# Regrouping DMAs split anew between two queues, and a load moved one place back, in a recommender kernel

## The chip, the cores and the metric

The kernel runs on one core of one Trainium2 chip. A time is the device time of one execution in microseconds (us). The trace is one profiled execution of the kernel, whose span goes from the first to the last instruction. The engines are TensorE (PE; PEld is its weight load), VectorE (DVE), ScalarE (ACT), GpSimd (POOL) and SyncE (SP). SP, ACT and POOL each have a queue of their own, from which they issue DMAs in the order written.

## The reference, cut to what matters

For each of 512 queries there is a history of 50 rows of 256 numbers. Two things are computed from it: an attention by a small network (scores from query, history row, their difference and their product), and a four-head attention with the same mask. Both are mixed by one last layer with a layer norm.

```python
act_in = concatenate([qe, history, qe - history, qe * history], axis=-1)
h = prelu(act_in @ W1.T + b1, a1)
h = prelu(h @ W2.T + b2, a2)
scores = where(mask, (h @ W3.T + b3)[..., 0], neg_inf)
interest = einsum('bs,bsd->bd', softmax(scores), history)
# q, k, v of 4 heads from query and history; k and v need history @ Wk.T, history @ Wv.T
mha = (softmax(where(mask, q k / sqrt(HD), neg_inf)) v) @ out_w.T + out_b
z = concatenate([interest, mha], axis=-1) @ Wo.T + bo
out = prelu(layernorm(z) * ln_w + ln_b, ao)
```

## The kernel before, in words

The work goes in 26 sets (NS) of 20 queries, the last of 12. One set passes through these stations:

- **load** (L229 to L235, issued at L233 by SP): 1 MB of history goes into one of six buffers of `hist` (RING). The load of set n waits until `pool_rows` of set n-6 has read that buffer (`pool_done`).
- **flip** (L741, VectorE): two transposes in blocks of 32x32 write `flip`, one of two buffers. The buffer must have been emptied by the regrouping of two sets before.
- **shuffle** (L218 to L225, issued at L224): 16 DMAs of 64 KB each carry block rows of `flip` to other partitions, into `hT`, one of three buffers. They are the "regrouping DMAs" of this document. Number x of them moves block x % 4 to partitions 32*(x//4) and on. Each queue takes a range of x: SP 0 to 8, ACT 9 to 11, POOL 12 to 15, set by `FROM_SP, FROM_ACT = 9, 12` (L59). Each queue first waits for the flips of its set, and for the second layer three sets before, which frees the buffer of `hT`.
- **times_query** (L750, VectorE): two multiplications by the query; they wait until all 16 regrouping DMAs have landed.
- **first_layer, scores_of, pool_rows, logits_of, second_layer, turn_pooled, turn_p** (PE). In step n, PE does the first layer and logits and second layer of set n, scores of set n-1, and pool_rows of set n-2.
- VectorE's add (L758) and first prelu (L765) stand between the first and second layer; the mask (L770) and ScalarE's exponential follow.

VectorE's step n is, in this order: flips of set n+2, first multiplication of set n+1, add and prelu of set n, mask of set n-1, second multiplication of set n+1. ScalarE's step n begins with spreading the query of set n+2 and with its share of the shuffle of that set.

Every six sets or so a block of up to 120 queries is finished (BLOCKS): in steps 8, 14, 20 and 24, PE also does `block_values` and `block_mix`, and VectorE and GpSimd the layer norm; GpSimd's stream has `root` and the store to the output for them, behind its share of a shuffle.

SP's queue has a written order. The loads of sets 0 to 3, the weights and the shuffles of sets 0 to 2 come first, then loads 4 and 5. From there on a shuffle of set n is followed by the load of set n+3:

```python
for n in range(3, NS):
    shuffle(sp, n, 0, FROM_SP, shuffled)
    if n + RING - 3 < NS:
        load(n + RING - 3)
```

What stands behind a waiting instruction in a queue waits with it.

Of the kernel before, what the change touches and what calls it, by code (L numbers as in the profile page):

```python
# [20 lines left out]
def at_least(engine, semaphore, count):  # L21

    if count <= 0:
        return
    engine.wait_ge(semaphore, count)


def rec_kernel(nc, mask, query, history, w1_t, wq_t, wk, wv_t, out_w, wo_t, columns, rows, out):
# [17 lines left out]
    NS = NF + 1  # L46
# [3 lines left out]
    RING = 6  # L50
# [5 lines left out]
    R_LAST = B - BLOCKS[NB][0] * GB  # L56
    WARM_UP = 24
    STAY_WARM = 5
    FROM_SP, FROM_ACT = 9, 12  # L59
    LOGITS, FIRST, SECOND, SOFT, HEADS = 0, 2, 4, 6, 7  # L60
    KQ_BANKS = ((0, 1), (7, 5), (4, 3), (0, 1))
    QBK = 6
# [6 lines left out]
    with ExitStack() as ctx:  # L69
# [3 lines left out]
        def sem(name):  # L73
            return ctx.enter_context(nc.semaphore(name))
# [121 lines left out]
        shuffled = [sem(f"shuffled{k}") for k in range(3)]  # L196
# [21 lines left out]
        def shuffle(engine, n, first, last, landed):  # L218

            engine.wait_ge(flipped, J * (n + 1))  # L220
            at_least(engine, layer2, n - 2)
            for x in range(first, last):
                i, j = x % K, x // K
                engine.dma_start(hT[j * T:(j + 1) * T, n % 3, i, :, :, :, :].rearrange("p c j g t -> p (c j g t)"),  # L224
                                 flip[i * T:(i + 1) * T, n % 2, j, :]).then_inc(landed[n % 3], 16)  # L225

        @block.sync
        def _(sp):
            def load(n):  # L229
                parts, step_ = (P, E) if n < NF else (E_LAST * SJ, E_LAST)  # L230
                at_least(sp, pool_done, n - RING + 1)
                base = history[n * GB, 0:1, 0:1]
                sp.dma_start(hist[0:parts, n % RING, :, :, :].rearrange("p g j d -> p g (j d)"),  # L233
                             bass.AP(base.tensor, base.offset, [[J * D, parts], [step_ * S * D, G], [1, J * D]])
                             ).then_inc(ld_hist[n % RING], 16)  # L235

            def load_weight(dst, src, signal):
                sp.dma_start(dst, src.rearrange("(t p) d -> p t d", p=P)).then_inc(signal, 16)  # L238

            for r in range(2):  # L240
                load_weight(query_n[:, 2 * r:2 * r + 2, :], query[r * B // 2:(r + 1) * B // 2, :], ld_query[r])
            load(0)
            load_weight(wqT[:, :, :], wq_t, ld_wq)
            load_weight(wk_n[:, :, :], wk, ld_wk)
            load(1)
            shuffle(sp, 0, 0, FROM_SP, shuffled)
            load(2)
            shuffle(sp, 1, 0, FROM_SP, shuffled)
            load(3)
            shuffle(sp, 2, 0, FROM_SP, shuffled)  # L250
            load_weight(outw_n[:, :, :], out_w, ld_late)
            load_weight(woT[:, :, :], wo_t, ld_late)
            load_weight(wvT[:, :, :], wv_t, ld_late)
            for n in range(4, RING):
                load(n)
            for n in range(3, NS):
                shuffle(sp, n, 0, FROM_SP, shuffled)
                if n + RING - 3 < NS:
                    load(n + RING - 3)

            sp.wait_ge(y_ready, NB + 1)
            sp.dma_start(out[B - R_LAST:B, :], y[0:R_LAST, :]).then_inc(last_stored, 16)

            sp.wait_ge(stored, 16 * NB)
            sp.wait_ge(last_stored, 16)
# [327 lines left out]
        def _(act):  # L593
# [21 lines left out]
            def keep_rows():  # L615
                act.wait_ge(rows_turned, 1)
                act.activation(to_row[:, :], bank[HEADS][0:GB, 0:P], ACT.Copy, scale=BIG).then_inc(rows_kept, 1)
                act.activation(to_row_last[:, :], bank[HEADS][0:B_LAST, P:2 * P], ACT.Copy, scale=BIG
                               ).then_inc(rows_kept, 1)
                act.copy(not_row[:, :], bank[HEADS][0:E, 2 * P:3 * P]).then_inc(rows_kept, 1)  # L620
                act.copy(not_row_last[:, :], bank[HEADS][0:E_LAST, 3 * P:4 * P]).then_inc(rows_kept, 1)
# [10 lines left out]
            def spread_query(n):  # L632


                e_n = per_set(n)
                at_least(act, qhT_ready, C * (n - 1))
                pieces = [(e, i, max(e * SJ, i * T), min((e + 1) * SJ, (i + 1) * T))
                          for e in range(e_n) for i in range(K) if max(e * SJ, i * T) < min((e + 1) * SJ, (i + 1) * T)]
                for e, i, r0, r1 in pieces:
                    ins = act.copy(view(qn, ((n % 2) * C * K + i) * G * T + r0 - i * T,  # L640
                                        [(K * G * T, C), (T, G), (1, r1 - r0)]),
                                   view(qT, n * GB + e, [(B, C), (e_n, G), (0, r1 - r0)]))
                ins.then_inc(qn_ready, 1)

            def activate2(n):

                w = per_set(n) * SJ
                if n == 0:
                    act.wait_ge(signs, 6)
                act.wait_ge(layer2, n + 1)  # L650
                at_least(act, scores, n)
                act.activation(view(h2, 0, [(P, G * J), (1, w)]), bank_view(SECOND, 0, [(512, J), (P, G), (1, w)]),  # L652
                               ACT.Relu, bias=b2_s[:, :], scale=side_of[:, 0:1]).then_inc(h2_ready, 1)

            def take_exp(n):
                w = J * per_set(n) * SJ
                act.wait_ge(masked, n + 1)
                at_least(act, p_turned, n)
                act.activation(log_p[:, 0:w], log_t[:, 0:w], ACT.Exp, bias=small[:, n % 2:n % 2 + 1], scale=-1.0,  # L659
                               accum_out=small[:, 2 + n % 2:3 + n % 2]).then_inc(exped, 1)  # L660

            def place_p(n):
                rows_ = per_set(n) * SJ
                act.wait_ge(p_turned, n + 1)
                act.copy(p_w[0:rows_, :, :, :].rearrange("p j g m -> p (j g m)"), bank[SOFT][0:rows_, 0:D]  # L665
                         ).then_inc(p_placed, 1)

            def take_pooled(n):
                act.wait_ge(pool_done, n + 1)
                act.wait_ge(recips, n + 1)  # L670
                act.activation(pooled[:, :], bank[SOFT][:, D:2 * D], ACT.Copy,  # L671
                               scale=small[:, 4 + n % 2:5 + n % 2]).then_inc(pooled_kept, 1)
# [11 lines left out]
            def take_values(t, src, rows_):  # L684
                act.wait_ge(v_done, t + 1)
                for et in range(C):
                    ins = act.activation(vT[:, et, 0:rows_], src[:, et * P:et * P + rows_], ACT.Identity,
                                         bias=inb_c[:, 2 * C + et:2 * C + et + 1])
                ins.then_inc(v_ready, 1)

            def step(n):
                here = lambda back: 0 <= n - back < NS
                if here(-2):
                    spread_query(n + 2)
                    shuffle(act, n + 2, FROM_SP, FROM_ACT, shuffled)
                if n == 0:
                    keep_rows()
                for t in range(NB):
                    if n == BLOCKS[t][1] + 2:
                        take_values(t, bank[HEADS][:, D:2 * D], (BLOCKS[t][1] - BLOCKS[t][0]) * GB)  # L700
                if here(2):
                    take_pooled(n - 2)
                if here(1):
                    take_exp(n - 1)
                if n == 3:
                    act.wait_ge(mix_done, 1)
                    act.copy(w_mix[:, :, :].rearrange("p c e -> p (c e)"), bank[HEADS][:, :]).then_inc(mix_kept, 1)
                if here(0):
                    activate2(n)
                if here(2):  # L710
                    take_heads(n - 2)
                if here(1):
                    place_p(n - 1)
# [2 lines left out]
            act.wait_ge(query_kept, 2)  # L716
            act.wait_ge(cleared, 8)
            spread_query(0)
            shuffle(act, 0, FROM_SP, FROM_ACT, shuffled)
            act.wait_ge(signs, 4)  # L720
            keep_q(0)
            keep_q(1)
            keep_heads(0)
            keep_heads(1)
            spread_query(1)
            shuffle(act, 1, FROM_SP, FROM_ACT, shuffled)
            keep_heads(2)
            keep_heads(3)
            for n in range(NS + 2):
                step(n)  # L730
# [273 lines left out]
```

## Time and profile before

| | us |
|---|---|
| median of 3 runs | 320.94 (317.86 to 322.9) |
| the profiled execution, its own time | 320.02 |
| its span | 318.0 |
| mean granted clock of TensorE | 0.914 |
| PE busy | 261.8 (82%) |
| VectorE busy | 190.7 (60%) |
| ScalarE busy | 123.1 (39%) |
| GpSimd busy | 65.2 (21%) |
| DMA queue of SP | 44.35 MB, 49.9% of 16 engines |
| DMA queue of GpSimd | 7.67 MB, 9.7% |
| DMA queue of ScalarE | 5.52 MB, 7.1% |

Busy time is a share of the whole span, over stretches with different limits. Issuing a DMA does not count as busy on SP and ACT, but does on POOL. DMA shares are the time that packets took, as a share of 16 engines' span, so they hold queueing inside the engines too.

### The profile page before, as it was taken

What the parts mean: (1) busy time and instruction counts of PE and PEld (TensorE: products, weight loads), DVE (VectorE), ACT (ScalarE), POOL (GpSimd) and SP (SyncE); (2) the same over time, 40 slices, a digit from 0 to 9 for tenths busy, and PEclk for the clock granted to TensorE, in tenths of its full rate; (3) what the DMA queues carried; (4) which work ended last, traced back from release to release, by engine and by line L of the source; (5) the groups of instructions that cost most, each with busy time, mean ns of one, the idle gap of its engine ahead of it and who ended that gap; (6) DMA issues with size and microseconds to landing.
All of it is one profiled execution on the core that took longest, in us unless ns stands there. A gap on an engine that the chain in (4) does not pass through costs nothing.

```text
span 318.0 us, 5599 instructions
## 1 busy us (share of the span) xinstructions
PE 261.8 (82%) x1956; PEld 113.5 (36%) x1956; DVE 190.7 (60%) x321; ACT 123.1 (39%) x417; POOL 65.2 (21%) x146
## 2 busy tenths in 40 slices
PE   8696992898986997949949989598599894999860
PEld 7522231353332443414313434233234341344440
DVE  1799644764838719855477199662882976543320
ACT  2463340433544424514524445244442451332410
POOL 8422202211221111312202203122022230200000
PEclk9799697699997999987989999989799997899995
DMA  7987999657797685894974868959658494400000
GB/s 205 346 241 210 253 304 287 153 186 194 188 253 198 178 210 141 241 269 94 253 218 100 229 203 234 277 105 276 188 170 243 134 218 125 132 3 0 13 0 9
DMA packets 36081, 57.89 MB, mean 182 GB/s; under 512 B 9000, under 2 KB 11136, under 8 KB 36054
## 3 DMA queue, kind: packets, MB, share of 16 engines
q1 hardware_dynamic: 26991, 44.35, 49.9%
q0 software_dynamic: 3600, 7.67, 9.7%
q10 hardware_dynamic: 5462, 5.52, 7.1%
q8 instruction: 15, 0.25, 0.4%
q14 instruction: 13, 0.10, 0.1%
HBM read 29.72 MB, written 0.52 MB: 95 GB/s over the span
## 4 chain that ended last, share of the span: by engine, by line
PE 34%; SPq 24%; DMA 21%; DVE 12%; issue 6%; DVEq 0%; POOLq 0%; ACT 0%; POOL 0%; ACTq 0%
PE psum L333 30%; SPq L224 21%; DMA hT<-flip 17%; DVE qhT L750 5%; DMA hist<-in_history_dram 4%; DVE h L765 3%; DVE h L758 2%; PE psum L423 2%; SPq L233 2%; DVE flip L741 1%; PE psum L398 1%; SPq L238 1%; DVE query_n L895 0%; DVE w_n L901 0%; DVE w_n L899 0%
## 5 line engine op out<-in xcount | busy, mean ns | idle before, releaser
L750 DVE TENSOR_TENSOR qhT<-hT,qn 128x1024 f32<-128x1024 f32 x52 | 63.1, 1216 | 72.6 <-DMA hT<-flip 70.6
L224 POOL DMA_DIRECT2D hT<-flip x104 | 51.4, 500 | 168.3 <-DVE flip L741 160.4
L741 DVE STREAM_TRANSPOSE flip<-hist 128x1024 f32<-128x1024 f32 x52 | 61.3, 1215 | 9.0 <-DMA hist<-in_history_dram 9.0
L333 PE MATMUL psum<-h,w2T 64*128 64x500 f32 (+1 forms) x104 | 33.7, 729 | 36.8 <-DVE h L765 36.7
L333 PE MATMUL psum<-hT,w1T 128*64 128x512 f32 x208 | 58.5, 689 | 0.0
L333 PE MATMUL psum<-qhT,w1T 128*64 128x512 f32 x208 | 49.0, 592 | 0.0
L640 ACT COPY qn<-qT 128x200 f32<-128x200 f32 (+1 forms) x205 | 43.4, 318 | 0.9 <-DVE qhT L750 0.8
L652 ACT ACTIVATE h<-psum,b_s,side_of 128x1000 f32<-128x1000 f32 (+1 forms) x26 | 30.7, 1181 | 24.8 <-PE psum L333 24.8
L671 ACT ACTIVATE pooled<-psum,small 128x256 f32<-128x256 f32 x26 | 12.3, 474 | 68.3 <-PE psum L333 59.2
L659 ACT ACTIVATE log_p<-log_t,small 128x250 f32<-128x250 f32 (+1 forms) x26 | 13.0, 500 | 56.3 <-DVE small L770 56.3
L333 PE MATMUL psum<-hT,kq 128*32 128x256 f32 x416 | 28.2, 389 | 2.8 <-issue 2.8
L758 DVE TENSOR_TENSOR h<-psum,u 128x500 f32<-128x500 f32 (+1 forms) x26 | 17.3, 665 | 18.4 <-PE psum L333 18.4
L333 PE MATMUL psum<-hist,p_w 125*32 125x256 f32 (+1 forms) x416 | 27.4, 380 | 0.5 <-ACT p_w L665 0.5
L333 PEld LDWEIGHTS psum<-qhT,w1T 128*64 128x64 f32 x208 | 15.0, 139 | 31.3 <-issue 30.5
L333 PEld LDWEIGHTS psum<-h,w2T 64*128 64x128 f32 x104 | 8.8, 208 | 44.1 <-DVE h L765 41.5
L333 PEld LDWEIGHTS psum<-hT,w1T 128*64 128x64 f32 x208 | 14.6, 158 | 25.1 <-issue 23.1
L765 DVE SCALAR_TENSOR_TENSOR h<-h,columns_c 128x500 f32<-128x500 f32 (+1 forms) x26 | 19.1, 733 | 0.9
L333 PEld LDWEIGHTS psum<-hT,kq 128*32 128x32 f32 x416 | 13.6, 111 | 12.7 <-issue 4.0
L333 PEld LDWEIGHTS psum<-hist,p_w 125*32 125x32 f32 (+1 forms) x416 | 12.8, 109 | 9.5 <-ACT p_w L665 1.1
L333 PE MATMUL psum<-h,w_x 128*32 128x250 f32 x200 | 15.7, 385 | 0.0
L316 POOL TENSOR_TENSOR rstd<-rstd,minus_half 120x1 f32<-120x1 f32 (+2 forms) x5 | 3.5, 697 | 57.8 <-DVE rstd L888 57.8
L423 PEld LDWEIGHTS psum<-ident,pooled 128*128 128x128 f32 x52 | 5.9, 157 | 21.3 <-issue 20.1
(140 smaller groups left out, 224.7 us busy)
## 6 DMA issues: line engine op xcount, KB each, us to landing
hist<-in_history_dram SPq DMA_DIRECT2D x25, 1024.0 KB, 6.5
hT<-flip SPq DMA_DIRECT2D x234, 64.0 KB, 4.4
hT<-flip POOLq DMA_DIRECT2D x104, 64.0 KB, 3.4
hT<-flip ACTq DMA_DIRECT2D x78, 64.0 KB, 3.8
hist<-in_history_dram SPq DMA_DIRECT2D x1, 600.0 KB, 6.7
query_n<-in_query_dram SPq DMA_DIRECT2D x2, 256.0 KB, 4.2
woT<-in_wo_t_dram SPq DMA_DIRECT2D x1, 512.0 KB, 6.5
rows_b<-in_rows_dram POOLq DMA_DIRECT2D x1, 384.0 KB, 6.7
```

What stands on the lines that cost most here:

```text
L224: engine.dma_start(hT[j * T:(j + 1) * T, n % 3, i, :, :, :, :].rearrange("p c j g t -> p (c j g t)"), flip[i * T:(i + 1) * T, n % 2, j, :] ...
L233: sp.dma_start(hist[0:parts, n % RING, :, :, :].rearrange("p g j d -> p g (j d)"), bass.AP(base.tensor, base.offset, [[J * D, parts], [ste ...
L333: return pe.matmul(o, l, r, start=first, stop=last, skip_group_check=True)
L423: ins = pe.transpose(bank[HEADS][:, c * P:(c + 1) * P], pooled[:, c * P:(c + 1) * P], ident[:, :])
L640: ins = act.copy(view(qn, ((n % 2) * C * K + i) * G * T + r0 - i * T, [(K * G * T, C), (T, G), (1, r1 - r0)]), view(qT, n * GB + e, [(B, C ...
L652: act.activation(view(h2, 0, [(P, G * J), (1, w)]), bank_view(SECOND, 0, [(512, J), (P, G), (1, w)]), ACT.Relu, bias=b2_s[:, :], scale=sid ...
L659: act.activation(log_p[:, 0:w], log_t[:, 0:w], ACT.Exp, bias=small[:, n % 2:n % 2 + 1], scale=-1.0, accum_out=small[:, 2 + n % 2:3 + n % 2 ...
L671: act.activation(pooled[:, :], bank[SOFT][:, D:2 * D], ACT.Copy, scale=small[:, 4 + n % 2:5 + n % 2]).then_inc(pooled_kept, 1)
L741: dve.transpose(view(flip, (n % 2) * K * SLOTS + j * G * T, [(J * G * T, C), (SLOTS, K), (1, G * T)]), view(hist, (n % RING) * G * J * D + ...
L750: dve.tensor_tensor(view(qhT, (n % 2) * K * SLOTS + c * J * G * T, dims), view(hT, (n % 3) * K * SLOTS + c * J * G * T, dims), view(qn, (( ...
L758: dve.tensor_tensor(view(h1, 0, [(P, G), (SJ, e), (1, SJ)]), bank_view(FIRST + n % 2, 0, [(P, G), (SJ, e), (1, SJ)]), view(u, n * GB, [(e, ...
L765: dve.scalar_tensor_tensor(valid, valid, a1_c[:, :], valid, ALU.mult, ALU.max).then_inc(h1_ready, 1)
```

## The change

The two limits of the split change, so that SP issues x = 0 to 5, ScalarE none, and GpSimd x = 6 to 15. ScalarE's three calls of `shuffle` go. In SP's loop the load behind the shuffle of set n is that of set n+2 in place of n+3; loads 0 to 5 stand where they stood.

```diff
-    FROM_SP, FROM_ACT = 9, 12
+    FROM_SP, FROM_ACT = 6, 6
...
                 shuffle(sp, n, 0, FROM_SP, shuffled)
-                if n + RING - 3 < NS:
-                    load(n + RING - 3)
+                if RING <= n + RING - 4 < NS:
+                    load(n + RING - 4)
...
                 if here(-2):
                     spread_query(n + 2)
-                    shuffle(act, n + 2, FROM_SP, FROM_ACT, shuffled)
...
             spread_query(0)
-            shuffle(act, 0, FROM_SP, FROM_ACT, shuffled)
...
             spread_query(1)
-            shuffle(act, 1, FROM_SP, FROM_ACT, shuffled)
```

The waits for a landed set (`wait_shuffled`) and GpSimd's call of `shuffle` take their counts and ranges from the same two numbers.

## Rows read from the trace of the kernel before

**Rows 1.** The page: chain of waits that ended last, by engine and by line.

```profile
PE 34%; SPq 24%; DMA 21%; DVE 12%; issue 6%; DVEq 0%; POOLq 0%; ACT 0%; POOL 0%; ACTq 0%
PE psum L333 30%; SPq L224 21%; DMA hT<-flip 17%; DVE qhT L750 5%; DMA hist<-in_history_dram 4%; DVE h L765 3%; DVE h L758 2%; PE psum L423 2%; SPq L233 2%; DVE flip L741 1%; PE psum L398 1%; SPq L238 1%; DVE query_n L895 0%; DVE w_n L901 0%; DVE w_n L899 0%
```

**Rows 2.** The chain in order of time, one step: start, length (us), what.

```profile
144.06 6.61 PE psum L333 x40
151.15 0.51 SPq L224
...
155.52 0.59 SPq L224
156.16 4.73 DMA hT<-flip
161.08 1.23 DVE qhT L750
```

**Rows 3.** Waits, 70.4 to 279.8 us: us in total, times, longest.

```profile
SPq L233 <- PE psum L333: 71.8, 18, 8.9
...
DVE qhT L750 <- DMA hT<-flip: 63.3, 13, 7.9
```

**Rows 4.** Timeline, 142 to 153 us: start, length, engine, line, what, count.

```profile
142.38 2.35 DVE L741 STREAM_TRANSPOSE flip<-hist 128x1024 f32<-128x1024 f32 x2
...
145.02 1.97 POOL L224 DMA_DIRECT2D hT<-flip  x4 [8.92 <-DVE flip L741]
...
145.79 1.23 DVE L750 TENSOR_TENSOR qhT<-hT,qn 128x1024 f32<-128x1024 f32 x1 [1.06 <-DMA hT<-flip]
...
149.25 0.68 DVE L758 TENSOR_TENSOR h<-psum,u 128x500 f32<-128x500 f32 x1 [2.23 <-PE psum L333]
...
150.68 0.37 SPq L233 DMA_DIRECT2D hist<-in_history_dram  x1
...
151.15 5.79 SPq L224 DMA_DIRECT2D hT<-flip  x9
...
152.16 2.35 DVE L741 STREAM_TRANSPOSE flip<-hist 128x1024 f32<-128x1024 f32 x2
```

**Rows 5.** Windows: length, busy time of each engine, PE clock, DMA share, GB/s.

```profile
43.50:70.40 26.90, 20.10 (x141) 8.52 (x140) 15.40 (x21) 9.11 (x30) 3.92 (x8) 0.81 0.80 230
...
70.40:279.80 209.40, 179.41 (x1399) 73.74 (x1398) 134.10 (x204) 88.20 (x304) 43.32 (x86) 0.93 0.73 194
...
249.03:256.86 7.83, 7.83 (x68) 3.13 (x67) 7.73 (x16) 4.38 (x16) 2.75 (x5) 1.00 0.43 94
279.78:290.33 10.55, 10.55 (x92) 4.76 (x91) 3.28 (x8) 3.24 (x10) 0.00 (x0) 1.00 0.00 1
```

**Rows 6.** Tiles hT and hist: issues (ns min/median/max) and landing times, by queue.

```profile
L224 POOL DMA_DIRECT2D hT<-flip x104: 496/498/569, 13.0 to 273.0; - x104
...
DMA to landing us min/median/max: 2.0/3.4/7.9
...
L224 SPq DMA_DIRECT2D hT<-flip x234: 507/591/1702, 12.4 to 276.3; - x117
...
DMA to landing us min/median/max: 1.9/4.4/10.1
...
L233 SPq DMA_DIRECT2D hist<-in_history_dram x26: 373/374/797, 1.8 to 254.2; - x26
...
DMA to landing us min/median/max: 5.4/6.5/12.1
```

**Rows 7.** Windows, a load alone and SP's shuffles alone: columns as above.

```profile
161.00:163.00 2.00, 0.00 (x0) 0.00 (x0) 1.88 (x3) 0.00 (x0) 0.00 (x0) 1.00 1.03 400
163.50:165.00 1.50, 1.27 (x4) 0.30 (x4) 1.50 (x4) 0.60 (x2) 0.00 (x0) 0.74 1.06 208
```

**Rows 8.** Timeline of VectorE, 43 to 50 us.

```profile
47.45 2.37 DVE L741 STREAM_TRANSPOSE flip<-hist 128x1024 f32<-128x1024 f32 x2 [4.02 <-DMA hist<-in_history_dram]
```

## The prediction

> **What bounds the kernel now.** I read the chain of waits first. PE holds 34% of it, but SP's own queue holds 24% (21% on L224, the regrouping DMAs) and DMA 21%, 17% of it regrouping transfers in flight [rows 1]. The chain in order of time shows how: the tensor work of a step (40 matmuls: first layer, scores, pooling) ends, nine SP issues follow one by one from 151.15 to 156.1 us, the last transfer flies 4.73 us, and only then does VectorE multiply by the query, and do the rest up to the second layer [rows 2]. The list of waits says why SP starts so late: the load at L233 waits for PE's pooling, 18 times, 71.8 us in 209 us; VectorE's multiply waits 63.3 us for the regrouping [rows 3]. In one set of the timeline: flips end at 144.73; GpSimd issues its four at 145.02; SP's nine wait until 151.15, behind the load at 150.68 that needs a hist buffer [rows 4]. So the order in SP's queue, not the amount of any engine's work, sets the end: the 20 steps from 70.4 to 279.8 us take 10.47 us each, with PE clock granted 0.93 and DMA at 0.73, while a step without waits takes 7.83 us, at granted clock 1.00 (2.4 GHz) [rows 5].
>
> **The change, part by part.**
>
> *The load one place back.* Before, load(n+3) stood behind shuffle(n) and waited for pool_rows(n-3), which PE does in step n-1; shuffle(n+1), whose flips VectorE makes at the head of step n-1, stood behind it. After, load(n+2) stands there and waits for pool_rows(n-4), in PE's step n-2. That is done before the flips of set n+1 are, so it holds nothing up. Removed from the path: the 6.4 us from flips' end to SP's first issue [rows 4]. Late next: the load itself. It now leaves about 3.9 us after the flips of the set two ahead of its own; with 0.4 us to issue, a landing of 6.5 us (median) and 2.35 us of flips, that ring is 13.1 us per two steps, 6.6 a step; with the longest landing, 12.1 us, 9.4 a step [rows 4, 6].
>
> *Nine, three, four becomes six, none, ten.* SP: six issues by 0.64 us (5.79/9) are 3.9 us instead of 5.8, 78 issues fewer in all. ScalarE: 78 issues fewer and no wait for the flips in its stream; I cost that at nothing, as nothing on the chain waits for ScalarE [rows 1]. GpSimd: 156 issues more by 0.49 us (1.97/4), 77 us more work, ten in 4.9 us per set, behind nothing but its own start 0.3 us after the flips [rows 4]. Its own two waits per block (the root, the store) stay where they are and free it before the next flips end.
>
> *The ring of the regrouping.* From the end of flips: GpSimd 0.3 + 4.9 + the last landing, 2.0 / 3.4 / 7.9 us (shortest, median, longest); SP 3.9 + 1.9 / 4.4 / 10.1 [rows 6]. At the medians 8.6 and 8.3. Then the multiply 1.2, the pieces from add to the next flips 2.91 (149.25 to 152.16), and flips 2.35 [rows 4]: 6.46 us. This ring passes two steps, since flips run two sets ahead: (8.6 + 6.46)/2 = 7.5 us a step. Today the same ring is 144.73 to 161.08, 16.35, and (16.35 + 6.46)/2 = 11.4 in that pair [rows 2, 4]. I take the medians: SP's shuffles no longer queue right behind a 1 MB load, but GpSimd's last four will fly while it arrives. With the shortest landings it is 6.8, with the longest 9.9.
>
> *DMA engines.* 0.73 of 209.4 us over 20 sets is 7.6 us a set [rows 5]. By parts: a load alone moves at 400 GB/s, 2.6 us; regrouping from SP's queue alone at 208 GB/s, 5.0 us [rows 7]. Nothing is moved more or less than before, so this is a floor of 7.6 a step, close under PE's 7.83.
>
> *Which descriptors.* Ten instead of four transfers per set are issued by GpSimd. Its 104 issues took 496, 498, 569 ns (shortest, median, longest) [rows 6], and in the set shown VectorE's multiply (145.79) ran inside the four [rows 4]: none was held, so I take 0.49 for all ten. The Trainium skill ("SBUF — State Buffer", section "SBUF: two separate sides") speaks against this change: while VectorE runs an operation in a mode that takes both of its SBUF ports, as a copy of fp32 within SBUF does, GpSimd cannot write the descriptors of its DMAs, and they wait; it advises the queues of SP and ScalarE instead. No row here shows such a wait. By that rule six more transfers a set could be held for up to the length of a VectorE operation each, which is the last of the rivals.
>
> *Sum, 20 steps.* Floors are PE 7.83, DMA 7.6, ring 7.5, load 6.6. With three of them this close they will collide at times; I choose 8.2, 0.4 over the highest, as DMA would stand at 93%. Bounds: 7.83, and 9.4 (the ring of the longest load landing, near that of the longest regrouping). Three block steps in this stretch (8, 14, 20) are hidden in waits now and add 10.55 - 7.83 = 2.7 us each [rows 5]: 20 x 8.2 + 8.2 = 172.2 instead of 209.4, so -37.2 (bounds -44.6 to -13.2).
>
> *Steps 2 and 3*, 43.5 to 70.4 us: 26.9 us with PE busy 20.1 at clock 0.81 [rows 5]; flips wait 4.02 us for a load [rows 8] that stands behind three weight loads and nine shuffles in SP's queue. Six shuffles instead of nine, twice, take 3.8 us out ahead of it. I take -5 with the wait after it; bounds 0 and -9 (two steps of 7.83 and 2 us of weight mixing).
>
> *Head and tail.* Before step 2, SP saves three issues a set (1.9 us) and GpSimd gains six (3.0 us), each as priced above. I put 0, bounds -1 and +1. After 279.8 us no load is left: 0.
>
> Sum -42.2 on the profiled execution's 320.0 us (span 318.0 and 2 around it), which stands 0.9 under the median of 320.94: **278 us**. Its own range is 266 to 290.
>
> **Rivals.** The changes tell from nothing beyond about 2%: 314.5 to 327.4 us.
>
> *Transfers become the bound.* At 93% of the engines' time the landings stretch towards the longest seen, and a step is 9.2 instead of 8.2. For it: DMA share is 1.03 to 1.06 where a load or shuffles run [rows 7]. Against: the engines idle a quarter of the time now [rows 5], and shuffles no longer sit behind a load. 20 x 9.2 + 8.2 = 192.2, -17.2, and -3 at steps 2 and 3: 300 us. 15%.
>
> *No change: GpSimd's issues stretch somewhat.* Let one take p. The ring is (0.3 + 10p + 3.4 + 6.46)/2 a step, with the block steps' work hidden in its waits as today. At 10.2 us a step, p = 1.02, the gain on 20 steps is down to 5.4 us; at p = 1.08 it is nothing. The trace shows no issue near that, but also never more than four at once, so a full descriptor ring or a held port is not excluded. Time 320 us. 7%.
>
> *Slower: every GpSimd issue waits for a VectorE operation.* With p = 1.2 us (the length of a flip or multiply [rows 4]) the ring is 22.2 for two steps, 11.1 a step: 222 instead of 209.4, 332 us. It decides against the change from p = 1.15 on (10.8 a step, 327.4 us). For it: VectorE works 134 of the 209 us, so an issue seldom finds it idle [rows 5]. Against it: the longest of 104 issues, 0.569 [rows 6]. 6%. This is what the Trainium skill's page on SBUF would make of it, were VectorE's operations of that kind.
>
> *That the load still holds SP up* would need pool_rows(n-4) later than flips of set n+1; pooling would have to slip a whole step, which I give nothing of its own.
>
> **Numbers.** 72% for 278, 15% for 300, 7% no change, 6% slower. Range 266 to 303: it leaves out the last two and some of the tail of the second. Faster 0.87, same 0.07, slower 0.06.
>
> **What would show it.** SP's wait at L233 for PE falls from 71.8 us to under 10; the chain's share of SPq from 24% to below 10%, PE's rising over 50%; GpSimd issues x260 with a median still near 0.5 us; PE clock in the long stretch above 0.97; DMA share there near 0.9; first-layer starts 7.8 to 8.6 us apart, block steps about 3 more. Wrong if GpSimd's mean issue exceeds 0.7 us, if flips begin to wait for loads in most sets, or if VectorE still waits over 30 us for regrouping.

## The result, and the profile after

The changed kernel takes 298.69 us (median, 296.59 to 300.89) beside 321.12 for the kernel before: ratio 0.933, 95% interval 0.921 to 0.946. That is faster, inside the range of 266 to 303, but only half of the gain of 42 us that was forecast. Some executions of a kernel take over 1.5% longer than its fastest: the medians here are of all executions, the ratios leave those out, and the traces of the runs called e5, e7 and e8 below are of such longer ones.

The chain of waits after, by engine and by line, answers to [rows 1]:

```profile
PE 45%; DMA 18%; DVE 15%; POOL 9%; issue 8%; SPq 1%; DVEq 0%; POOLq 0%; ACT 0%; ACTq 0%
PE psum L333 42%; DMA hT<-flip 15%; POOL hT L224 9%; DVE flip L738 6%; DVE qhT L747 4%; DMA hist<-in_history_dram 3%; PE psum L423 2%; PE psum L398 1%; DVE h L762 1%; DVE h L755 1%; SPq L224 1%; DVE query_n L892 0%; DVE w_n L896 0%; DVE stats L881 0%; DVE w_n L898 0%
```

SP's queue is gone from the chain (24% to 1%). In its place stand GpSimd's issues, 9%, and still 15% of regrouping in flight. The waits of steps 4 to 23 after (total, times, longest), against [rows 3]:

```profile
SPq L233 <- PE psum L333: 7.3, 9, 1.6
```

```profile
DVE qhT L747 <- DMA hT<-flip: 29.5, 10, 6.4
```

The load no longer holds SP up (71.8 to 7.3 us); VectorE's wait for regrouping is halved (63.3 to 29.5), not gone. The windows after, for steps 2 and 3, for steps 4 to 23, and for two steps alone, 6 and 10 (columns as in [rows 5]):

```profile
43.50:69.40 25.90, 20.89 (x143) 8.71 (x142) 16.08 (x22) 8.88 (x30) 9.81 (x21) 0.86 0.80 225
...
69.40:258.80 189.40, 174.08 (x1399) 71.90 (x1398) 132.88 (x204) 87.77 (x304) 102.30 (x206) 0.95 0.73 212
...
86.10:98.40 12.30, 9.23 (x67) 3.67 (x66) 6.72 (x11) 4.78 (x16) 4.90 (x10) 0.88 0.93 266
125.10:132.90 7.80, 7.80 (x67) 3.10 (x67) 7.11 (x12) 4.35 (x16) 5.03 (x10) 1.00 0.95 273
```

The 20 steps took 209.4 us and take 189.4; steps 2 and 3 lost 1.1; the end after them took 38.2 and takes 36.0; the head is as it was: together 23.2, the difference of the spans (318.0 and 294.8). Taken step by step from the first-layer starts, the floor of PE is reached often (8 of the 20 steps take 7.8, and the block steps 8, 14 and 20 take 10.8). Four steps, 6, 11, 16 and 22, take 12.4, 15.2, 11.0 and 11.5: 18.7 us over the floor, of 24.6 in the whole stretch.

Step 6 in the timeline of the changed kernel, VectorE, SP and GpSimd in turn:

```profile
78.36 2.35 DVE L738 STREAM_TRANSPOSE flip<-hist 128x1024 f32<-128x1024 f32 x2
...
92.78 1.23 DVE L747 TENSOR_TENSOR qhT<-hT,qn 128x1024 f32<-128x1024 f32 x1 [5.54 <-DMA hT<-flip]
...
80.74 3.69 SPq L224 DMA_DIRECT2D hT<-flip  x6
84.48 0.58 SPq L233 DMA_DIRECT2D hist<-in_history_dram  x1
...
81.00 4.90 POOL L224 DMA_DIRECT2D hT<-flip  x10 [6.68 <-DVE flip L738]
```

and in its chain of waits (start, length, what):

```profile
81.00 4.41 POOL hT L224 x9
85.41 7.25 DMA hT<-flip
...
92.78 1.23 DVE qhT L747
```

SP's load goes out at 84.48, behind the six issues, 3.8 us after the flips' end at 80.73. GpSimd issues until 85.90, and its last transfer lands only at 92.66, 6.8 us later. What the DMA engines did from 86.0 to 89.5 us (queue, kind: packets, MB, share of 16 engines; q1 is SP's, q0 GpSimd's):

```profile
q1 hardware_dynamic: 422, 0.86, 88.9%
q0 software_dynamic: 23, 0.03, 3.8%
```

The load took the engines and GpSimd's transfers, already issued, got 3.8% of them. It goes so in more than half of the sets. From the issues and landings of sets 4 to 25: in 13 sets a load left 3.7 to 4.7 us after the flips, and GpSimd's last landing came 4.4 to 6.8 us after its last issue; in the other 9 the load left at 5.1 or later, or there was none, and it came 1.4 to 2.3 us after. GpSimd's last issue ends between the two, at 5.2 in most sets.

The Trainium skill ("DMA: Bandwidth & Descriptors", section "Queues, rings and completion order") says that a DMA engine takes the queue rows that have work in turn, draining one packet of a row before it switches, and that a packet holds some 9 to 17 descriptors, at most 64. The row above does not settle whether that rule holds here: its 422 pieces of the load's queue are 26 for each of 16 engines, an estimate that takes them as evenly spread, and no run shows how many of them make one packet in the page's sense. What is measured is that GpSimd's transfers were all but shut out for these 3.5 us.

### The profile page after: what moved, and what is told of

Same layout as the page of the kernel before. It is cut to its first block, busy times and chain, and to the rows that moved or that the text cites. A ratio compares the mean times of both kernels' runs of the same rounds, so it can differ in the third digit from the quotient of the medians.

```text
span 294.8 us, 5576 instructions
## 1 busy us (share of the span) xinstructions
PE 256.5 (87%) x1956; PEld 111.5 (38%) x1956; DVE 190.9 (65%) x321; ACT 122.8 (42%) x417; POOL 141.9 (48%) x302
## 4 chain that ended last, share of the span: by engine, by line
PE 45%; DMA 18%; DVE 15%; POOL 9%; issue 8%; SPq 1%; DVEq 0%; POOLq 0%; ACT 0%; ACTq 0%
PE psum L333 42%; DMA hT<-flip 15%; POOL hT L224 9%; DVE flip L738 6%; DVE qhT L747 4%; DMA hist<-in_history_dram 3%; PE psum L423 2%; PE psum L398 1%; DVE h L762 1%; DVE h L755 1%; SPq L224 1%; DVE query_n L892 0%; DVE w_n L896 0%; DVE stats L881 0%; DVE w_n L898 0%
## 5 line engine op out<-in xcount | busy, mean ns | idle before, releaser
L224 POOL DMA_DIRECT2D hT<-flip x260 | 128.0, 500 | 98.8 <-DVE flip L738 89.5
L747 DVE TENSOR_TENSOR qhT<-hT,qn 128x1024 f32<-128x1024 f32 x52 | 62.8, 1212 | 36.7 <-DMA hT<-flip 36.7
L333 PE MATMUL psum<-hT,w1T 128*64 128x512 f32 x208 | 57.9, 684 | 1.3 <-DMA hT<-flip 1.3
L333 PE MATMUL psum<-h,w2T 64*128 64x500 f32 (+1 forms) x104 | 32.2, 699 | 22.2 <-DVE h L762 22.2
L333 PE MATMUL psum<-hT,kq 128*32 128x256 f32 x416 | 27.3, 379 | 0.0
L333 PEld LDWEIGHTS psum<-hT,w1T 128*64 128x64 f32 x208 | 14.3, 154 | 24.6 <-issue 22.3
```

The costliest lines, as they stand in the source:

```text
L333: return pe.matmul(o, l, r, start=first, stop=last, skip_group_check=True)
L747: dve.tensor_tensor(view(qhT, (n % 2) * K * SLOTS + c * J * G * T, dims), view(hT, (n % 3) * K * SLOTS + c * J * G * T, dims), view(qn, (( ...
```

## The experiments

The theory: what counts is whether a load reaches the DMA engines ahead of a set's last regrouping DMAs (order; the expectations of e1 to e4 call it the collision theory). Rivals: the engines cannot move 2 MB faster than in 9 us (throughput, the second rival of the prediction, whose 300 us fits the measured time); and GpSimd as the issuer of ten. The kernel before, timed beside each group, took 320.31, 319.58 and 321.32 us.

**The load's move alone (e1), and the split alone (e2).** Each is half of the diff shown ahead:

```diff
# e1: only the load
-                if n + RING - 3 < NS:
-                    load(n + RING - 3)
+                if RING <= n + RING - 4 < NS:
+                    load(n + RING - 4)
# e2: only the split
-    FROM_SP, FROM_ACT = 9, 12
+    FROM_SP, FROM_ACT = 6, 6     # and no shuffle from ScalarE
```

> Only the load is moved one place back; the split stays 9 SP, 3 ScalarE, 4 GpSimd. Collision theory (a load that reaches the DMA engines before a set's last regrouping DMAs holds those up for its whole burst; in the changed kernel the load leaves 3.7 us after the flips while GpSimd issues until 5.2): with nine SP issues the load leaves 5.8 us or more after the flips, behind all others, so regrouping is complete 8 to 8.5 us after the flips and the long steps vanish: 275 to 286 us. Rival, throughput (the DMA engines cannot move 2 MB a step faster than about 9 us): same bytes, so 295 to 303 us, as the changed kernel.

> Only the split is changed to 6, 0, 10; the load of set n+3 stays behind the shuffle of set n. Both theories: SP still waits some 70 us for pooling at the load, as before, and the six issues behind it take 1.9 us less than nine, which is 1 us a step: 298 to 310 us. If the split is what brought most of the gain, it is at 300 or below; if the load's place is, above 305. Collision theory adds that GpSimd's last landing comes 4 us or more after its last issue whenever a load leaves before it.

The load's move alone: 287.05 us, ratio 0.896 (0.890 to 0.901). The split alone: 307.74, ratio 0.953 (0.943 to 0.963). So the parts give -33 and -13 (-15 by the ratio), and both together -22: put on top of the load's move, the split costs 11.6 us. The load alone came out 1 us above what the order theory gave, far below the throughput rival; its regrouping was complete 7.0 to 11.7 us after the flips, not within 8 to 8.5. In the split alone SP waits for pooling longer than before, and than the 70 us expected (steps 4 to 23, total, times, longest):

```profile
SPq L233 <- PE psum L333: 98.5, 18, 9.6
```

The late landings are there too: in the 16 sets from 4 on whose load left 4.7 us or less after the flips, GpSimd's last landing came 3.6 to 6.5 us after its last issue (4 or more was expected; three of them fell short), and in the other 6 sets 1.3 to 2.5.

**Nine and seven (e3).** The changed kernel with one line:

```diff
-    FROM_SP, FROM_ACT = 6, 6
+    FROM_SP, FROM_ACT = 9, 9
```

> The changed kernel with nine SP issues and seven of GpSimd, none of ScalarE. Collision theory: the load now leaves 5.8 us after the flips, and GpSimd's seventh issue ends at 3.8, so no load goes ahead of a regrouping DMA of its set; GpSimd's last landing 1.5 to 2.6 us after its last issue in all sets, VectorE's wait for regrouping under 15 us, 273 to 286 us. Throughput rival: 295 to 303 us.

280.82 us, ratio 0.874 (0.867 to 0.881). Its 20 steps:

```profile
70.57:240.67 170.10, 167.08 (x1397) 69.50 (x1396) 132.70 (x203) 88.00 (x304) 72.43 (x146) 1.00 0.81 235
```

170.1 us for the same bytes: the throughput rival falls, and PE is busy 167.1 of it at granted clock 1.00. One part of the expectation missed: GpSimd's last landing still comes up to 6.7 us after its issue in some sets. There it is mostly the load of the set before that is in the way. In set 9, whose flips end at 96.47 and whose GpSimd issues start 0.3 us later, the queues from 95.9 to 98.9 us show (packets, MB, share of 16 engines):

```profile
q1 hardware_dynamic: 472, 0.90, 101.8%
q0 software_dynamic: 1, 0.00, 0.0%
```

That load reaches the engines before the flips end and is nearly through when GpSimd's last transfers are issued, so regrouping of sets 4 to 25 is complete 7.0 to 11.1 us after the flips, and not 9.6 to 14.0 as in the 13 sets above. VectorE's wait for regrouping over the whole span was 18.6 us, so "under 15" missed as well.

**Eight and eight (e6)** (the same line with 8, 8):

> Eight SP issues, eight of GpSimd. Order theory: SP's load leaves 5.2 us after the flips, GpSimd's eighth issue ends at 4.2, so the load still comes last: 278 to 288 us, the same as nine and seven within noise. If the time goes with the number of GpSimd's issues: halfway between seven (280.8) and ten (298.7), 286 us or more.

281.88 us, ratio 0.878 (0.869 to 0.887), 20 steps in 172.2 us. Not halfway to ten: the number of GpSimd's issues does not set the time as long as the load leaves behind them.

**The load held back, three ways,** with the split 6, 0, 10 as it is. Each puts one wait ahead of `load(n + RING - 4)`:

```diff
+                    sp.wait_ge(shuffled_p[n % 3], 16 * (K * K - FROM_ACT) * (n // 3 + 1))   # e4: GpSimd's ten have landed
+                    sp.wait_ge(qhT_ready, C * n)          # e5: set n-1 multiplied
+                    sp.wait_ge(issued, n + 1)             # e9: GpSimd's ten are issued
# e9, in GpSimd's stream behind its shuffle of set n + 2:
+                    pool.memset(mark[:, n + 2:n + 3], 0.0).then_inc(issued, 1)
```

> The changed kernel, split 6, 0, 10 as it is, but SP waits before each load until GpSimd's ten DMAs of the set before it in the queue have landed. Collision theory: GpSimd's last landing 1.5 to 2.6 us after its last issue everywhere, so regrouping is complete at 7.5 us and steps return to 8 us, unless the load, which leaves 3.5 us later, now lands after the flips that need it: 275 to 290 us. Throughput rival: the wait only leaves the DMA engines idle for longer, 300 us or more.

> The changed kernel with its split 6, 0, 10, but SP waits before the load of set n+2 until VectorE has made the second multiplication of set n-1, which comes 5.8 us after the flips of set n where nothing is late; GpSimd's last issue is then out (5.2). Order theory (what counts is whether a load reaches the DMA engines before or after a set's last regrouping DMAs): the load no longer cuts in, regrouping is complete 7 to 9 us after the flips, 278 to 288 us, near the kernel with nine and seven. If GpSimd as the issuer is what costs: 293 to 300 us, since ten issues stay. Throughput rival: 295 to 303 us.

> The changed kernel, split 6, 0, 10. GpSimd signals after the last of its ten issues of a set (a one-column memset), and SP waits for that before the load that follows the set. The load then leaves 5.4 us after the flips or later in every set, also where VectorE is behind PE, which is where the kernel with the load after the multiplication still let it leave at 4.0 to 4.2. Order theory: no GpSimd tail over 5.5 us, no step of 11 to 15 us outside the block steps, stretch of 20 steps 168 to 176 us instead of 189.4, 277 to 287 us in all. If ten GpSimd issues themselves are the cost: 293 us or more.

Until the landing (e4): 300.86 us, ratio 0.938 (0.931 to 0.945), a miss. It made a new wait. The load now leaves so late that it stands ahead of the next set's regrouping, whose DMAs in SP's queue come behind it, and it lands late itself. So in 14 of the 17 sets from 8 to 24 GpSimd's last landing comes 4.8 to 6.3 us after its last issue again, where 1.5 to 2.6 was expected everywhere; in the sets where the load had left after everything (5 to 7) it was 1.5 to 2.5. Waits of SP in the long stretch, and of VectorE over the whole span:

```profile
SPq L233 <- DMA hT<-flip: 85.7, 19, 6.8
```

```profile
DVE flip L739 <- DMA hist<-in_history_dram: 31.5, 15, 5.0
```

By its time alone this run would have fitted the throughput rival; nine and seven does not.

Until the second multiplication (e5): 296.41 us (291.11 to 298.71), a miss too, with even the fastest execution above the 288 expected and the median in the range of both rivals, and my estimate of that point was wrong. The 5.8 us after the flips held for steps in which VectorE waits for PE. Where it does not, the multiplication ends 4.0 us after the flips, and the load leaves early after all (SP, then VectorE):

```profile
129.65 3.69 SPq L224 DMA_DIRECT2D hT<-flip  x6
133.74 0.37 SPq L233 DMA_DIRECT2D hist<-in_history_dram  x1
...
143.25 1.22 DVE L748 TENSOR_TENSOR qhT<-hT,qn 128x1024 f32<-128x1024 f32 x1 [7.19 <-DMA hT<-flip]
```

In sets 7, 12, 17 and 23 it left 4.0 to 4.2 us after the flips, and steps 6, 11, 16 and 22 took 12.0, 14.8, 11.8 and 12.6 us, the same four as in the changed kernel.

Until GpSimd has issued (e9): 281.69 us, ratio 0.879 (0.872 to 0.886), the 20 steps in 175.6 us:

```profile
68.62:244.25 175.63, 170.02 (x1398) 70.42 (x1397) 132.96 (x203) 87.92 (x304) 104.40 (x226) 0.98 0.79 229
```

The same set as in the timeline above, from VectorE's flips to its multiplication:

```profile
77.61 2.35 DVE L742 STREAM_TRANSPOSE flip<-hist 128x1024 f32<-128x1024 f32 x2
...
79.99 3.69 SPq L226 DMA_DIRECT2D hT<-flip  x6
85.29 0.37 SPq L235 DMA_DIRECT2D hist<-in_history_dram  x1
...
80.25 4.90 POOL L226 DMA_DIRECT2D hT<-flip  x10 [6.57 <-DVE flip L742]
...
86.79 1.23 DVE L751 TENSOR_TENSOR qhT<-hT,qn 128x1024 f32<-128x1024 f32 x1 [0.31 <-DMA hT<-flip]
```

The load leaves 5.3 us after the flips' end (79.96) instead of 3.8, and the multiplication starts 6.8 us after it instead of 12.1. The split is the changed kernel's; apart from a one-column memset a set only the order differs. That settles it for ten issues. Two GpSimd landings (5.9 and 6.0 us, in sets 13 and 14) and one step of 11.6 us lay above what was expected.

**The collision put into the good kernel (e10).** Nine and seven, with the load behind SP's sixth issue:

```diff
-                shuffle(sp, n, 0, FROM_SP, shuffled)
+                shuffle(sp, n, 0, 6, shuffled)
                 if RING <= n + RING - 4 < NS:
                     load(n + RING - 4)
+                shuffle(sp, n, 6, FROM_SP, shuffled)
```

> Nine and seven, but the load stands after the sixth of SP's nine regrouping DMAs, so it leaves 3.8 us after the flips as in the changed kernel and SP's last three fly behind it. Order theory: the collision is back, regrouping complete 10 to 12 us after the flips in the sets where it happens, 292 to 302 us against 280.8. If the number of DMAs of each queue is what counts: 278 to 284 us.

302.27 us, ratio 0.943 (0.935 to 0.952), 0.3 above the upper end of what the order theory gave. Here SP's own last three are the ones that wait, behind their own queue's load, so this run shows the price of the order inside one queue, not between two: in set 7 the load left at 84.09 and the multiplication started at

```profile
92.33 1.23 DVE L748 TENSOR_TENSOR qhT<-hT,qn 128x1024 f32<-128x1024 f32 x1 [5.49 <-DMA hT<-flip]
```

**A quarter of the load (e7).** The changed kernel; loads of sets 6 and later bring one of four groups of rows:

```diff
+                some = G if n < RING else 1
-                sp.dma_start(hist[0:parts, n % RING, :, :, :].rearrange("p g j d -> p g (j d)"),
+                sp.dma_start(hist[0:parts, n % RING, 0:some, :, :].rearrange("p g j d -> p g (j d)"),
                              bass.AP(base.tensor, base.offset,
-                                     [[J * D, parts], [step_ * S * D, G], [1, J * D]])
+                                     [[J * D, parts], [step_ * S * D, some], [1, J * D]])
```

> The changed kernel, but the loads of sets 6 and later bring only a quarter of their rows (256 KB of 1 MB; the rest of the buffer is what an earlier set left). All waits and issues stay. Order theory: the burst that cuts in is 0.7 us instead of 2.6, GpSimd's last landing 1.5 to 3.5 us after its last issue, steps at PE's 7.8 us: 268 to 276 us. Throughput rival says the same. If GpSimd's descriptors or its ten issues are the cost, little changes: 290 us or more.

275.27 us, ratio 0.862 (0.855 to 0.870), GpSimd's last landing 1.5 to 3.4 us after its issue from set 5 on, and the 20 steps:

```profile
72.10:241.20 169.10, 166.97 (x1397) 69.50 (x1396) 133.02 (x203) 87.56 (x304) 102.30 (x206) 1.00 0.55 155
```

All of GpSimd's 260 issues are still there, so they are not what costs; the burst is. Fewer bytes are moved too, so this run says nothing against the throughput rival.

**Steps 2 and 3 (e8, e11).** Nine and seven, with the regrouping of set 3 moved ahead of load 5 and of the three weight loads, then that of set 4 ahead of the weight loads as well:

```diff
# e8: order in SP's queue
             load(4); shuffle 3; outw_n, woT, wvT; load(5); shuffle 4; load(6) ...
# e11
             load(4); shuffle 3; load(5); shuffle 4; outw_n, woT, wvT; load(6); shuffle 5; load(7) ...
```

> Nine and seven, and in SP's queue the regrouping of set 3 stands ahead of the three weight loads and of load 5 instead of behind them. Order theory: the first multiplication of set 3 starts near 48 us instead of 52 to 53, so steps 2 and 3 lose 4 to 5 us: 275 to 278 us against 280.8. If the weights, now later, hold PE at step 3, or the place doesn't matter: 280 us or more.

> Nine and seven, with set 3 ahead of load 5 and sets 3 and 4 ahead of the three weight loads in SP's queue. In the kernel with only set 3 moved ahead, step 2 fell to 9.3 us but step 3 took 14.3, as set 4 stood behind the weights and load 5. Order theory: step 3 falls to 10 to 12, 268 to 274 us. If PE then waits for the weights in step 3, no gain over 274.5.

e8: 274.45 us (269.49 to 277.81), e11: 274.36, ratio 0.849 (0.842 to 0.857); 0.6 below and 0.4 above the ranges given for them. Steps 2 and 3 of nine and seven, of e8 and of e11:

```profile
41.47:70.57 29.10, 22.65 (x142) 9.08 (x141) 16.06 (x22) 8.82 (x30) 6.84 (x14) 0.76 0.81 229
```

```profile
40.80:64.40 23.60, 20.48 (x143) 8.63 (x142) 14.49 (x21) 9.28 (x30) 6.84 (x14) 0.86 0.89 237
```

```profile
44.07:62.53 18.46, 18.46 (x141) 7.91 (x140) 12.73 (x19) 8.74 (x30) 6.87 (x14) 0.95 0.91 274
```

So in nine and seven the order sets these two steps as well: 29.1, 23.6, 18.5 us, in the last with PE never idle. Whether load 5 or the weights cost more was not told apart. e11 gained 5 us more there, but its step 1 took 13.5 us against 10.0, and the two kernels' times cannot be told apart. Both beat the kernel before and the changed one.

## Why the prediction was wrong

What was right. The load behind which SP stood was the bound, and freeing it gave 33 us by itself. PE's floor is 7.83 us a step and block steps add 3. GpSimd's ten issues take 0.50 us each (the tile's row, ns min/median/max, and landing times, against [rows 6]):

```profile
L224 POOL DMA_DIRECT2D hT<-flip x260: 498/498/626, 12.8 to 256.1; - x130
...
DMA to landing us min/median/max: 1.9/2.6/7.4
```

Both rivals with GpSimd's issues stretching had nothing to them: 260 issues, none over 0.63 us. The rule of the Trainium skill's page "SBUF — State Buffer" (section "SBUF: two separate sides"), that VectorE in a mode that takes both of its SBUF ports can lock GpSimd out of writing its descriptors, showed no trace in these issues either.

What failed is the step "The ring of the regrouping": "I take the medians: SP's shuffles no longer queue right behind a 1 MB load, but GpSimd's last four will fly while it arrives." The collision was seen, and then priced at GpSimd's median landing, 3.4 us. Over all its DMAs the median even fell, to 2.6, as the row shows. But the ring needs the last landing of a set, and that was 4.4 to 6.8 us in 13 of 22 sets (counted from the end of the last issue; the 3.4 and 2.6 count from an issue's start). At 6.8 the ring is (0.3 + 4.9 + 6.8 + 6.46)/2 = 9.2 us a step, at 4.4 it is 8.0. In the longest step, 11, a pause of GpSimd of 2.4 us among the issues of the set waited for is part of the delay (last section). The stretch came to (189.4 - 8.2)/20 = 9.06 instead of 8.2, which is 17.2 us of the 19 that were missing; steps 2 and 3 add 3.9, and the end, put at 0, gave 2.2 back, all of it after VectorE's last instruction, where no run was made. The bounds of the stretch (-44.6 to -13.2) held its -20.0: it was the value chosen between them that failed. (The ring "with the longest" landing, 9.9 in the prediction, comes to 10.2 with SP's 10.1 and to 9.8 with GpSimd's 7.9; nothing else was worked out from it.)

Nor is this the second rival, though its 300 us is close to what was measured and landings did stretch as it said. That rival had the DMA engines full. Their share over the stretch is 0.73 after as before [rows 5], not near 0.9 as forecast; it is 0.93 in step 6, which took 12.4 us, and 0.95 in step 10, which kept to PE's floor; and nine and seven moves the same bytes in 170.1 us. The range of 266 to 303 took in 298.7 only because it reached up to this rival's 300 (the forecast's own range ended at 290), so that it held is luck. With the split as it is and only the load held back until GpSimd had issued, the stretch took 175.6 us against the 172.2 forecast: the sum was near for a kernel with the load in the right place.

The second miss is steps 2 and 3, -5 forecast and -1.1 found. Taking six SP issues out ahead of load 4 did bring it forward, and the flips of set 4 ended 3.3 us earlier. But the regrouping of set 3 then flew beside loads 4 and 5 and the weights that stand ahead of it, as the chain after shows (start, length):

```profile
42.03 10.22 DMA hT<-flip
```

Its first multiplication came only 1.5 us earlier. The runs e8 and e11 show the price of that order in nine and seven; in the changed kernel it was not tried.

Why the load leaves early in just some sets: it needs pooling, and SP's six issues ended; where VectorE is late against PE, pooling is long done when the flips end. The four long steps come two or three steps behind step 4 and the block steps, where VectorE has extra work; that this work sets them off was argued from the timeline and not tried.

Of the signs named ahead: SP's wait under 10 us, SP's share under 10%, GpSimd's issue near 0.5 and block steps came as said; PE's share of the chain (45%, over 50 forecast), the clock (0.95, over 0.97 forecast), the DMA share and the first-layer starts (four steps of 11.0 to 15.2 us) did not. Of the three signs of being wrong none came clearly: VectorE's wait for regrouping, named at over 30 us, was 29.5 in the 20 steps and 36.7 over the whole span.

## What to carry to other kernels

When one queue is made shorter, its next large transfer leaves sooner: look at what other queues still have to issue at that moment, for a 1 MB load can go ahead of all of it. Price a barrier on many DMAs by the landing of the last one beside that load, not by a median over all. Two changes that are good apart (-33 and -13 us) can cost each other 24. Here the splits that keep the load behind all of GpSimd's issues, nine and seven (280.8 us) and eight and eight (281.9), were better partners of the load's move than six and ten (298.7). The old split, also with nine issues on SP, stood at 287.1; what moving ScalarE's three to GpSimd gave there was not traced.

## What was not expected of the hardware

GpSimd paused between two of its DMAs, waiting for nothing that the profile shows. The longest pause in the changed kernel took 2.4 us:

```profile
128.59 3.44 POOL L224 DMA_DIRECT2D hT<-flip  x7 [1.73 <-DVE flip L738]
134.44 1.48 POOL L224 DMA_DIRECT2D hT<-flip  x3 [2.41 <-issue]
```

Counting all its DMAs, stores and the one load included, 129 had been issued by then. With eight and with seven a set, in other sets and at other times, the pause (2.4 and 2.7 us) again follows the 129th. In the kernels with ten a set a second one, of 1.4 us, follows the 239th. The kernel before issues only 109. VectorE stood idle for 1.3 of the 2.4 us, so a VectorE operation did not hold GpSimd through all of it. What makes or ends the pause was not tried.
